# RWKV block with gated FFN: down and output projection as seven block products

## What was changed

Down and output projection are computed for a pair of chunks (times) and a pair of 128-channel blocks at once, in seven products over halves of the contraction. With 12 block pairs of the hidden dimension and 4 of the attention output in one sum, a product is 12 + 4 matmuls of 128x128 by 512 columns. Four channel pairs (`u`) of four chunk pairs (`p`) make 28 products of 16 matmuls per chunk pair. The result has channels on the partitions, so the output tensor is transposed, and the residual is read from a transposed copy of x. Down and output weights leave SBUF: their sums are made once on VectorE in the first stage (`dp_sums`), stored to HBM in f16 and loaded 512 KB per product. h_act and outp become f16; their sums (`h_sums`, `o_sums`) are made on VectorE. Products are combined by ScalarE copies (`d_copy`), GpSimd adds and VectorE adds (`c_out`).

The k/r units of the next pair (16) are placed among the products of this one: four products, and then two k/r units for every three products. The copies of gate/up and k/r weights in HBM are gone: rows are read again from the f32 or i32 input through GpSimd's queue, which casts. Layernorm statistics move into the quads, with two tiles' statistics in one ScalarE instruction; the DMA transpositions of all 8 time tiles of a pair are issued together after the quads. In a quad the first product is copied into PSUM and TensorE adds on it, so two VectorE adds of six go. Two of the scan's VectorE instructions (512 wide) become one over both.

```diff
+D_SEQ = [(0, 1), (0, 5), (0, 6), (0, 2), (0, 7)]
+for u0 in range(1, NU):
+    D_SEQ += [(u0, 1), (u0 - 1, 4), (u0 - 1, 3), (u0, 6), (u0, 5), (u0, 2), (u0, 7)]
+D_SEQ += [(NU - 1, 4), (NU - 1, 3)]
+D_HEAD = 4
+for p0 in range(NP):
+    steps0 = [("d",) + um for um in D_SEQ[:D_HEAD]]
+    for g0 in range(G):
+        three0 = [("d",) + um for um in D_SEQ[D_HEAD + 3 * g0:D_HEAD + 3 * g0 + 3]]
+        if p0 + 1 < NP:
+            a0 = UPP * (p0 + 1) + 2 * g0
+            steps0 += [("kr", a0, 0), three0[0], ("kr", a0 + 1, 0), three0[1], three0[2]]
...
 # TensorE
-                def out_unit(i):
...
-                        te.matmul(ps_o[i % 2], h_act[c % 2][:, hg * TC + tt * D:hg * TC + (tt + 1) * D],
-                                  wd_bf[:, half, hg * 512:(hg + 1) * 512], start=(hg == 0), stop=False)
...
+                def d_product(p, u, m):
...
+                    if m == 6:
+                        te.wait_ge(sem["s_cw"], NU * p + u + 1)
...
+                    for k in range(KH):
...
+                        te.matmul(out, w[:, k * D:(k + 1) * D], h_op(k), start=(m in (1, 5) and k == 0),
+                                  stop=False, skip_group_check=True)
...
+                    for k in range(KO):
+                        ins = te.matmul(out, w[:, (KH + k) * D:(KH + k + 1) * D], o_op(k), start=False,
+                                        stop=(k == KO - 1), skip_group_check=True)
+                    ins.then_inc(sem["t_d"], 1)
...
                 def quad(p, k):
...
                     if k == 0:
+                        te.wait_ge(sem["v_c1"], NU * p)
+                        te.wait_ge(sem["v_c0"], NU * p)
...
 # ScalarE
+                def ln_flips(p):
...
+                    for t in range(8):
+                        sc.dma_start(out=xn[t // NT][:, :, (t % NT) * D:(t % NT + 1) * D], in_=xt_tile(8 * p + t),
+                                     transpose=True).then_inc(sem[f"xd{t // NT}"], 16)
...
+                    if p + 1 < NP:
+                        ln_flips(p + 1)
+                    for kind, i, m in STEPS[p]:
+                        if kind == "kr":
+                            if i % UPP:
+                                att_rec(i - 1)
+                            att_exp(i)
+                        else:
+                            d_copy(p, i, m)
...
 # VectorE
                 def att_den(a):
...
-                    ve.scalar_tensor_tensor(out=den, in0=ek, scalar=euv[:, g:g + 1], in1=SAB[:, 1, 0:TC],
-                                            op0=Alu.mult, op1=Alu.add)
-                    ve.scalar_tensor_tensor(out=zA, in0=zA, scalar=euv[:, g:g + 1], in1=SAB[:, 0, 0:TC],
+                    ve.scalar_tensor_tensor(out=zek, in0=zek, scalar=euv[:, g:g + 1], in1=SAB[:, :, 0:TC],
                                             op0=Alu.mult, op1=Alu.add)
...
+                def h_sums(p, k):
...
+                    ve.tensor_sub(hT[:, 0, k, :], b12, b11).then_inc(sem["v_ht"], 1)
+                    ve.tensor_sub(b12, b22, b12).then_inc(sem["v_ht"], 1)
...
+                        for _, v, n in STEPS[p][seen:-1]:
+                            c_out(p, v, n)
+                        att_out(UPP * (p + 2) - 1)
+                        c_out(p, STEPS[p][-1][1], STEPS[p][-1][2])
```

More of the change, by code:

```diff
@@ L25 @@
 R = 4
-NX = 4
+RD = 5
+RQ = 8
 NXR = 4
+NU = 4
 NM_INIT = 1.0e30
@@ L31 @@
 QP = HG // 2
-NPR = NCH // 2 - 1
+KH = HG // 2
+KO = G // 2
 PPQ = 14
 CPQ = 6
+CCQ = 4
+UPP = 2 * G
+NDP = 7 * NU
 GU = [(0, 0), (0, 1), (0, 2), (1, 0), (1, 1), (1, 2)]
@@ new lines @@
+ROWS = []
+ROW_AT = {}
+D_ROWS = []
+Q_ROWS = []
+for p0 in range(NP):
+    Q_ROWS.append(len(ROWS))
+    if p0:
+        for h0 in range(HG):
+            ROW_AT[("q", p0, h0)] = len(ROWS)
+            ROWS.append(("q", p0, h0))
+    D_ROWS.append(len(ROWS))
+    for kind0, i0, m0 in STEPS[p0]:
+        if kind0 == "d":
+            ROW_AT[("d", p0, (i0, m0))] = len(ROWS)
+            ROWS.append(("d", p0, (i0, m0)))
+        elif i0 % 2 == 0:
+            ROW_AT[("kr", p0 + 1, (i0 % UPP) // 2)] = len(ROWS)
+            ROWS.append(("kr", p0 + 1, (i0 % UPP) // 2))
@@ new lines @@
+D_ROWS.append(len(ROWS))
+Q_ROWS.append(len(ROWS))
+ROW_SLOT = []
+ROW_TURN = []
+ROW_PREV = []
+order0 = [4, 0, 1, 2, 3]
+for n0, (kind0, p0, i0) in enumerate(ROWS):
+    first0 = n0 in D_ROWS or n0 in Q_ROWS
+    if kind0 == "q":
+        if first0:
+            turn0 = order0 + list(range(RD, RQ))
+        s0 = turn0[(n0 - Q_ROWS[p0]) % RQ]
+    else:
+        s0 = order0[0]
+    if s0 < RD:
+        order0 = [s1 for s1 in order0 if s1 != s0] + [s0]
+    by0 = "d" if kind0 == "d" else "w"
+    seen0 = [n1 for n1 in range(n0) if ROW_SLOT[n1] == s0]
+    ROW_TURN.append(len([n1 for n1 in seen0 if (ROWS[n1][0] == "d") == (kind0 == "d")]) + 1)
+    ROW_SLOT.append(s0)
+    ROW_PREV.append(seen0[-1] if seen0 else None)
@@ L161, in build_nc @@
         ps_o = [es.enter_context(nc.psum_tensor(f"ps_o{i}", [D, 512], F32)).ap() for i in range(2)]
-        x_first = wd_bf[:, 1, 0:2 * NX * C].bitcast(F32)
+        bank_v = pair[0]
+        bank_w = ps_o
+        bank_dv, bank_dw = pair[0]
         def bank(kind, idx, m):
-            if kind == "kr" and idx >= 2 * G:
+            if kind == "kr" and idx >= UPP:
                 return pair[2 - idx % 2][m]
@@ new lines, in slot_free, with first_done @@
+        def slot_free(eng, n):
+            kind, p, i = ROWS[n]
+            s = ROW_SLOT[n]
+            if s >= RD and n - Q_ROWS[p] < RQ:
+                eng.wait_ge(sem["t_d"], NDP * p)
+            elif ROW_PREV[n] is not None:
+                eng.wait_ge(*row_done(ROW_PREV[n]))
+            elif s < R:
+                eng.wait_ge(*first_done(NS - R + s))
+            else:
+                eng.wait_ge(sem["ds6"], 16 * NU)
+        def first_done(n):
+            return sem[{"gu": "t_u", "kr": "t_r"}[RING[n][0]]], RING_END[n]
@@ L192, in loaded @@
[L192 to L198, removed]
-        def flips_landed(eng, c):
[L201 to L210, removed]
+            if l < 8:
+                return sem[f"xa{l}"], 16
@@ L216, in x_load @@
                 def x_load(l):
[L217 to L221, removed]
+                    p = l // 8
+                    if l >= 10 and l % 8 >= 2:
+                        sy.wait_ge(sem["s_xt"], l - 1)
+                    elif p >= 2:
+                        for j in range(2):
+                            sy.wait_ge(sem[f"st{2 * (l % 2) + j}"], 16 * NU * (p - 1))
@@ L240, in _, with res_load, out_store @@
-                for l in range(2 * NX):
+                def res_load(p, u, j):
+                    if u == 0 and p + 1 < NP:
+                        sy.wait_ge(sem["s_xt"], 8 * (p + 2))
+                    elif 4 * p + u:
+                        sy.wait_ge(sem[f"st{j}"], 16 * (NU * p + u))
+                    sy.dma_start(out=xr_tile(j), in_=out_block(xc_hbm, p, u, j)).then_inc(sem[f"xr{j}"], 16)
+                def out_store(p, u, j):
+                    sy.wait_ge(sem[f"v_c{j}"], NU * p + u + 1)
+                    sy.dma_start(out=out_block(out_hbm, p, u, j), in_=xr_tile(j)).then_inc(sem[f"st{j}"], 16)
@@ new lines, in dp_store, with d_load @@
+                def dp_store(u):
+                    sy.wait_ge(sem["v_dp"], 4 * (u + 1))
+                    for m in range(1, 8):
+                        sy.dma_start(out=dr_hbm[u, m - 1], in_=dps[M_SLOT[m]]).then_inc(sem[f"ds{M_SLOT[m]}"], 16)
+                def d_load(n):
+                    if n < D_ROWS[NP] and ROWS[n][0] == "d":
+                        p, (u, m) = ROWS[n][1:]
+                        slot_free(sy, n)
+                        if p == 0:
+                            sy.wait_ge(sem[f"ds{M_SLOT[m]}"], 16 * (u + 1))
+                        sy.dma_start(out=row_w(n), in_=dr_hbm[u, m - 1]).then_inc(row_landed(n)[0], 16)
@@ L241, in _ @@
+                for l in range(8):
                     x_load(l)
@@ L243, in _ @@
                 sy.dma_start(out=tft, in_=tf_hbm).then_inc(sem["io_tf"], 16)
[L244 to L251, removed]
-                    sy.dma_start(out=row_w(n), in_=(kr_bfd if kind == "kr" else gu_bfd)[row]
-                                 ).then_inc(sem[f"ldb{RING_SLOT[n]}"], 16)
@@ L289, in _ @@
-                out_store(8 * NCH - 1)
-                for i in range(NXR):
-                    sy.wait_ge(sem[f"st{i}"], 16 * len(range(i, 8 * NCH, NXR)))
+                x_load(8)
+                x_load(9)
+                dp_store(0)
+                dp_store(1)
+                x_load(10)
+                x_load(11)
+                x_load(12)
+                x_load(13)
+                dp_store(2)
+                x_load(14)
+                x_load(15)
+                dp_store(3)
+                for p in range(NP):
+                    if p and p + 1 < NP:
+                        for t in range(8):
+                            x_load(8 * (p + 1) + t)
+                    n0 = D_ROWS[p]
```

(104 more changed lines are left out.)

769 lines of the change are left out of this document (423 added, 346 removed).

## The program it belongs to

```python
xn = layernorm(x)                                 # x: (8, 4096, 1024) f32
k, r = xn @ Wk.T, xn @ Wr.T                       # 1024 x 1024 each
y = wkv_scan(-exp(time_decay), time_first, k, r)  # recurrence over time, per channel
attn = (sigmoid(r) * y) @ Wo.T
gate, up = xn @ (wg / 127).T, xn @ (wu / 127).T   # 3072 x 1024 int32 weights
ffn = (silu(gate) * up) @ (wd / 127).T            # 1024 x 3072 int32 weights
out = x + attn + ffn
```

## The kernel as it stood

| | before |
|---|---|
| median of the timed runs | 1299.5 us |
| span of the profiled execution, slowest core | 1297.5 us |
| spans of the 8 cores | 1295.8 to 1297.5 us |
| granted TensorE clock, all cores | 1.000 |
| VectorE busy | 912.4 us (70%) |
| ScalarE busy | 511.4 us (39%) |
| share of TensorE in the chain that ended last | 89% |
| waits of TensorE for ScalarE, all | 20.6 us, of which 16.1 before the first transpositions |

### Its profile

The page is one execution under the profiler, slowest core; times in us unless marked ns, Lnnn a source line. Parts: engine busy times, 40 slices in busy tenths (PEclk is TensorE's granted clock), DMA queues, the critical chain, the costliest instruction groups (busy, mean ns, idle before and its releaser), DMA issues.

```text
span 1297.5 us, 18534 instructions; the slowest of 8 cores (1295.8 to 1297.5 us)
## 1 busy us (share of the span) xinstructions
PE 1270.1 (98%) x5862; PEld 578.2 (45%) x5920; DVE 912.4 (70%) x1473; ACT 511.4 (39%) x874; POOL 35.0 (3%) x70
## 2 busy tenths in 40 slices
PE   4999999999999999999999999999999999999998
PEld 2444444444444444444444444444444444444443
DVE  5666666625897777787888777687888777767721
ACT  5555455412325444432333444433342444442200
POOL 0111112000000000000000000000000000000000
PEclk9999999999999999999999999999999999999999
DMA  9799989993534322475444232268353423213121
GB/s 230 151 182 182 221 184 174 184 253 106 122 98 114 98 76 87 146 152 140 115 114 127 85 98 84 79 163 179 97 128 109 125 78 98 92 55 98 51 81 57
DMA packets 80015, 162.70 MB, mean 125 GB/s; under 512 B 31664, under 2 KB 34736, under 8 KB 79792
## 3 DMA queue, kind: packets, MB, share of 16 engines
q1 hardware_dynamic: 45216, 130.05, 33.1%
q0 software_dynamic: 9360, 25.17, 13.5%
q10 hardware_dynamic: 25344, 6.29, 2.8%
HBM read 146.81 MB, written 33.55 MB: 139 GB/s over the span
## 4 chain that ended last, share of the span: by engine, by line
PE 89%; DVE 5%; DVEq 3%; issue 2%; ACT 1%; DMA 0%; ACTq 0%; SPq 0%
PE ps L384 28%; PE ps_o L462 21%; PE ps L374 14%; PE ps L378 14%; PE ps_o L469 7%; PE ps_o L384 5%; DVE work L698 1%; DVEq L705 1%; DVEq L693 1%; DVE work L706 1%; DVEq L711 1%; DMA x_all<-x_tm 0%; DVE work L696 0%; DVE kmax L684 0%; DVEq L665 0%
## 5 line engine op out<-in xcount | busy, mean ns | idle before, releaser
L462 PE MATMUL ps_o<-wd_bf,h_act 128*128 128x512 bf16 x1489 | 338.5, 379 | 2.5
L462 PEld LDWEIGHTS ps_o<-wd_bf,h_act 128*128 128x128 bf16 x1536 | 150.3, 98 | 181.2
L374 PE MATMUL ps<-xn,ring 128*128 128x512 f16 x896 | 213.3, 381 | 3.1 <-ACT xn L538 3.0
L378 PE MATMUL ps<-xn,ring 128*128 128x512 f16 x896 | 212.6, 380 | 0.0
L569 ACT COPY work<-ps 128x512 f32<-128x512 f32 x216 | 126.3, 586 | 177.9 <-PE ps L384 172.0
L543 ACT ACTIVATE work<-work 128x512 f32<-128x512 f32 x64 | 40.3, 630 | 263.4 <-DVE work L712 263.2
L374 PEld LDWEIGHTS ps<-xn,ring 128*128 128x128 bf16 (+1 forms) x896 | 87.7, 98 | 109.2 <-issue 5.2
L378 PEld LDWEIGHTS ps<-xn,ring 128*128 128x128 bf16 (+1 forms) x896 | 88.0, 98 | 106.8 <-issue 1.9
L384 PE MATMUL ps<-x_all,work 128*128 128x512 f16 x576 | 130.7, 379 | 1.5 <-ACT work L569 1.5
L469 PE MATMUL ps_o<-wo_bf,outp 128*128 128x512 bf16 x501 | 120.0, 379 | 0.6
L766 DVE TENSOR_TENSOR work<-work,ps 128x512 f32<-128x512 f32 x144 | 98.4, 683 | 16.5 <-ACT work L569 16.3
(11 more groups left out here) (76 smaller groups left out, 1186.7 us busy)
## 6 DMA issues: line engine op xcount, KB each, us to landing
ring<-kr_bfd SPq DMA_DIRECT2D x48, 512.0 KB, 4.5
ring<-gu_bfd SPq DMA_DIRECT2D x48, 512.0 KB, 4.3
xres<-x_tm SPq DMA_DIRECT2D x64, 256.0 KB, 4.5
out_tm<-xres SPq DMA_DIRECT2D x64, 256.0 KB, 4.5
x_all<-x_tm SPq DMA_DIRECT2D x28, 512.0 KB, 7.4
ring<-w_gu POOLq DMA_DIRECT2D x24, 512.0 KB, 10.5
gu_bfd<-ring SPq DMA_DIRECT2D x24, 512.0 KB, 7.9
outp<-gu_bfd SPq DMA_DIRECT2D x24, 512.0 KB, 5.0
```

Of the source, the lines that this page charges most:

```text
L374: ins = te.matmul(bank(kind, idx, 0), w[:, gc * D:(gc + 1) * D], xn[c % 2][:, gc, :], start=(gc == 0), stop=(gc == G - 1))
L378: ins = te.matmul(bank(kind, idx, 1), w[:, C + gc * D:C + (gc + 1) * D], xn[c % 2][:, gc, :], start=(gc == 0), stop=(gc == G - 1))
L462: te.matmul(ps_o[i % 2], h_act[c % 2][:, hg * TC + tt * D:hg * TC + (tt + 1) * D], wd_bf[:, half, hg * 512:(hg + 1) * 512], start=(hg == 0 ...
```

## Forecast, written ahead of the run

The prediction took TensorE, busy 98% of the span at full clock, as the bound. From 1297.5 us it took 54.9 for matmuls and added 11, 15 and 6 for waits and lateness: 1275 us, range 1250 to 1302.

## Timing with the edit

The edit cost 15.0% of the run time.

The changed kernel takes 1499.2 us (median of 4 runs, lowest 1485.5), where the kernel before takes 1299.6: a ratio of 1.150, 95% interval 1.144 to 1.157. The work did shrink, and the time grew by 200 us. In the runs further down, single cores of the same kernel often differ by some 30 us because of their clock, so those runs are read by the span of their profiled execution and by cores that are alike.

What follows compares the result with a forecast made beforehand.

Steps and rivals of the forecast that it cites:

- all new waits: TensorE waits at tails' starts (11 us) and ends (15 us), plus 6 us for VectorE's lateness: 32 us.
- The saving: Down and output projection: 256 of 2048 matmuls go at 0.2145 us each, 54.9 us, all on the path.
- No matmul becomes longer: All remaining TensorE work: each matmul keeps its 0.2145 us at full clock, so nothing was added for it.
- The tail's start: Eight transpositions, 10 us, precede ScalarE's first copy; TensorE has 6.9 us of products: 3.7 us lost, three times, 11 us.
- The quads: In a quad VectorE stays just below TensorE's 12 us: two adds go, four half-width sums and statistics come; no loss added.
- The tail's end: VectorE's queue holds about 13.5 us before the next quad, TensorE has 8.6: 5 us, three times, 15 us; lateness 6 more.
- The k/r units: In tails: 8.5 to 8.9 us per unit against 8.6 us of TensorE work, so VectorE ends some 2 us late.
- The strongest way to the other side: k/r units at 10 us instead of 8.6 from queued work: 48 x 1.4 = 67 us, about 1310 us; no separate chance.
- the main sum: Whole kernel: 1297.5 - 54.9 + 11 (tails' starts) + 15 (tails' ends) + 6 (VectorE's lateness) = 1275 us.

Runs made afterwards that it cites:

- the kernel with the fewest stops: Changed kernel with transpositions and layernorm steps reordered, down/output weight block sums made for one channel pair only: 1352.0 us, ratio 1.038 to the kernel before.

## Review

### Why the prediction was wrong

**The main cause.** The seven products take 256 matmuls away as forecast, 55 us. But around them the change put long work ahead of short work in queues that are served in order, and added loads and stores to the first stage, and TensorE stops for it: not busy for 184.4 us instead of 27.4. The prediction had 32 us for all new waits; they are 157. With the stops the granted clock fell from 1.00 to a mean of 0.91, which the prediction had at nothing: the remaining matmuls took 98.9 us longer in all. -55 + 157 + 99 is the 201 us that were measured. Of the 99 us, some 45 are the half clock at the stops, about 2 us for each of 21; some 50 are two stretches at a clock of 0.81, whose cause stays open. With the transpositions and the layernorm steps in another order and three quarters of the weight block preparation left out, the same products took 1352.0 us instead of 1499.2, the non-busy time fell to 104.6 us and the cost of the clock to 32.3. With all work kept and the three queues reordered, the two cores of the profiled execution that had no stretch at 0.81 took 1371.5 and 1381.4 us, its slowest core 1438.1. Some 77 us of new idle time are left even in the kernel with the fewest stops, so it stays slower than the kernel before.

**The saving was right.** The prediction took 0.2145 us for each of 256 matmuls, 54.9 us. The page after shows 5664 matmuls, and in the last stage, where nothing stops TensorE, 448 of them take 97.0 us, 0.2165 each.

**"No matmul becomes longer" was a step that failed.** The clock was taken as given, because it was 1.00 in the whole trace of before. That trace is of a TensorE that was never idle for more than 0.7 us at a time after the first 25 us. With three stops of 33 us in all put into the kernel before, and nothing else changed, the clock went to half at each of them on all cores, and the busy time grew by 2.2 us per stop, the mean of the eight cores. The Trainium skill, "TensorE: Matmul & The Clock Gate", Part 1, says that the array's clock is gated to 1.2 GHz when it has been idle; these traces agree, with 0.50 granted behind the stops. The slowest core of the changed kernel has 21 of them.

**The tail's start was mis-sized by a factor of four.** The prediction named the mechanism: eight transpositions ahead of ScalarE's first copy. It took 1.25 us each from one that was issued alone, 10 us, and had 3.7 us of waiting. Eight in a row took 17.7 to 22.0 us and TensorE waited 13.7 to 16.1 us, three times, 45.3 us where 11 were forecast. The issue time of a lone transfer was not that of eight in a row beside other loads; which of the two made it longer was not separated. Moved behind the copy, they cost 15.9 us of waits for the transposed tiles and 7 us at the scan instead.

**The quads were called safe, and lost most.** The prediction added up VectorE's work in a quad, found it just under TensorE's 12 us, and stopped there. The sum held: in a quad stage VectorE is busy 124.5 us, where the matmuls need 144. The sum of an engine's work says nothing of where in its queue the one short instruction stands that others wait for. A bias of 0.15 us stood behind nearly 5 us of sums, and TensorE stopped for up to 4.4 us, six times; the statistics of a tile stood ahead of adds that TensorE needed, and waited for the tile's load. In all 49.2 us, and the first quad stage ran at a clock of 0.80, in part from a stretch at 0.81. With these layernorm steps moved in VectorE's queue and nothing else changed, two quad stages fell from 209.5 and 190.1 to 163.3 and 163.7 us, and the kernel's slowest core from 1498.2 to 1421.4 us. Between cores with no stretch at 0.81 in these stages it is 192.6 to 163.3 us, and some 50 us in the whole.

**The first stage was not looked at.** The prediction did not mention it, as its matmuls are the same. The new weight block loads share GpSimd's queue with the weight rows and wait there for stores, 7.3 us ahead of a row that TensorE then waited 7.6 us for, and the rows themselves needed 14.0 us to land instead of 10.5 (medians). The stage went from 249.0 to 311.9 us, half of it stops and half the clock. With the block loads and sums made for one channel pair only it took 256.0 us at a clock of 0.99. So the preparation is the cause; how much of it is the order in the queue and how much the traffic is open. Spacing the block loads by seven rows instead of six, with their sums moved too, left the stage at 300 us.

**The tail's end came out near.** It was put at 15 us for three, and 6 us more for a VectorE that runs late; the quad's first products waited 20.4 us in three. No run tested the mechanism apart. The k/r units came slower than the forecast 8.5 to 8.9 us: in the first tail the sixteenth starts 134.5 us after the first, 9.0 us per unit, and over the three tails single ones took 7.8 to 11.8. The first instruction of the first and of the sixteenth unit on VectorE, start us, length us:

```profile
344.22 0.69 DVE L886 TENSOR_REDUCE kmax<-ps 128x1 f32<-128x512 f32 x1 [22.61 <-PE ps L474]
...
478.73 0.68 DVE L886 TENSOR_REDUCE kmax<-ps 128x1 f32<-128x512 f32 x1
```

**The strongest way to the other side was the wrong one.** It had the k/r units at 10 us each and 1310 us, because re-read weights and combining adds queue up. The units took 9.0 us. (Its 1310 also leaves out the 26 us that the main sum has for the tails' starts and ends; with them it is 1336.) The rows that are read again in 32 bit raised HBM reads from 146.8 to 243.3 MB, yet TensorE waited for such rows only in the first stage (27.7 us), where both kernels read the rows for the first time and in the same format.

**What stays open.** The stretches at 0.81 are worth 25 to 30 us of TensorE time apiece. In the kept traces each began within 9 us of a stretch at half clock, none occurred in the kernel before, and none in the kernel with few stops. But it is not shown that stops are needed for them. Of seven executions of the kernel before that were timed beside these runs, with no stop put in and no trace kept, two had a pair of cores at a mean clock of 0.967 or 0.968 that took 38 to 42 us longer than the undisturbed ones. Nor are stops enough: with those in the quads and at the tails' starts reduced and those of the first stage kept, six of eight cores still had one; with only those in the quads reduced, two had. What selects the moment and the cores was not found. The wait of 20 us at the tails' ends and what the spacing of the block loads should be were not tried further.

### What to carry to other kernels

When matmuls are taken away from a kernel that TensorE bounds, ask of each short instruction that TensorE waits for what stands ahead of it in its engine's queue, and price what stands there in a burst, not alone. Count every new stop of some microseconds above its length, here about 2 us more each for the clock behind it, and don't take a clock of 1.00 from a trace without stops. And look at the stages that the change only passes through: the preparation of weight sums in shared load queues made the first stage 63 us longer with the same matmuls in it.

### What the runs showed of the hardware

The clock has a third value between full and half. At 0.81 a window of 6 us holds 24 matmuls instead of 28, it lasts 160 to 163 us in all runs here, and it comes on the two cores of a pair (0 and 1, 2 and 3, and so on) at the same time, not on a whole die. The Trainium skill, "TensorE: Matmul & The Clock Gate", Part 1, has a peak-current limit of 13/16 that takes a whole die once a third core on it runs dense matmuls, and that holds while the load lasts. The value agrees; the rest does not: in the profiled kernel before, all eight cores ran dense matmuls at 1.000 for 1297.5 us, and each stretch at 0.81 ended with the matmuls going on.

A GpSimd addition and VectorE hinder each other. In the run with few stops two GpSimd additions took 4.23 us, where the median of one in the changed kernel is 1.28 us, and the VectorE instruction beside them 2.06 us instead of 1.28; start us, length us:

```profile
332.31 1.28 DVE L910 SCALAR_TENSOR_TENSOR work<-work,euv 128x1024 f32<-128x1024 f32 x1
...
339.48 4.23 POOL L405 TENSOR_TENSOR work<-work,xres 128x512 f32<-128x512 f32 x2 [13.73 <-DMA xres<-x_cm]
340.53 2.06 DVE L910 SCALAR_TENSOR_TENSOR work<-work,euv 128x1024 f32<-128x1024 f32 x1
342.52 1.23 DVE L912 COPY stt<-work 128x2 f32<-128x2 f32 x1
```

It is not the only place: on the slowest core of the changed kernel the 7 such VectorE instructions that a GpSimd addition overlapped took 2.06 us (median; the 57 others 1.28), the 5 such short copies 1.23 us (the 59 others 0.16). The k/r unit around them took 10.07 us instead of 8.2. The Trainium skill, "SBUF — State Buffer", says that GpSimd and VectorE share one pair of ports, which one of them holds for a whole instruction when both need it; the trace agrees in kind, and shows that the short copy behind is held up as well, 1.23 us instead of 0.16.
